# Two output banks in turn, full centred coordinates and shorter Newton steps in a recurrent attention kernel

**Profiler page.** How to read it: one execution, slowest core, us unless ns; L and a number is a source line. 1 busy time by engine, 2 the same in 40 slices (tenths; PEclk the granted TensorE clock), 3 DMA queues, 4 the chain that set the end, 5 groups by cost and what they waited for, 6 DMA issues and landing times.

```text
span 184.5 us, 3702 instructions; the slowest of 8 cores (177.8 to 184.5 us)
## 1 busy us (share of the span) xinstructions
PE 141.0 (76%) x1398; PEld 69.1 (37%) x1398; DVE 103.4 (56%) x367; ACT 102.0 (55%) x118; POOL 55.0 (30%) x113
## 2 busy tenths in 40 slices
PE   7989063795987748986986999798997699898620
PEld 7887021222433204333332334343462343334310
DVE  6875978598557654369288234624627543236310
ACT  2033154344479573677487236686868479997000
POOL 7543220604355741555338001201202612000000
PEclk9978855555699995798798559999999699999955
DMA  5893000220332242222312400020020112000000
GB/s 146 235 285 117 0 0 4 43 43 0 67 67 46 47 99 43 42 56 55 75 35 43 98 1 4 2 43 4 4 43 0 25 22 43 4 0 4 0 28 18
DMA packets 23271, 8.69 MB, mean 47 GB/s; under 512 B 20109, under 2 KB 22669, under 8 KB 23246
## 3 DMA queue, kind: packets, MB, share of 16 engines
q1 hardware_dynamic: 22958, 8.28, 19.0%
q10 hardware_dynamic: 288, 0.11, 0.2%
HBM read 3.60 MB, written 0.13 MB: 20 GB/s over the span
## 4 chain that ended last, share of the span: by engine, by line
PE 44%; DVE 31%; issue 10%; SPq 4%; POOL 3%; ACT 2%; DMA 1%; DVEq 0%; POOLq 0%; ACTq 0%
PE f_po L2384 17%; PE f_px L2384 16%; PE f_sc L2384 9%; SPq L1740 3%; DVE f_o_t L1989 2%; DVE f_qn L1975 2%; DVE f_vo L1766 2%; ACT f_e_sb L2364 2%; DMA f_q_own<-f_s_q 1%; SPq L1748 1%; DVE f_stat L1817 1%; DVE f_qko L1892 1%; DVE f_s L1709 1%; DVE f_tu L1717 1%; DVE f_rden L2003 1%
## 5 line engine op out<-in xcount | busy, mean ns | idle before, releaser
L2364 ACT ACTIVATE f_e_sb<-f_sc 128x1536 f32<-128x1536 f32 (+1 forms) x63 | 88.4, 1440 | 39.9 <-PE f_sc L2384 39.8
L2384 PE MATMUL f_po<-f_e_sb,f_vo 128*18 128x256 f32 (+3 forms) x560 | 42.5, 416 | 0.0
L2384 PE MATMUL f_sc<-f_q_oth,f_k_oth 32*128 32x256 f16 x280 | 21.5, 282 | 2.4 <-ACT f_e_sb L2364 2.2
L2384 PE MATMUL f_px<-f_late_s,f_o_t 128*128 128x160 f32 (+3 forms) x80 | 16.4, 333 | 8.7 <-DVE f_o_t L1989 8.3
L2384 PEld LDWEIGHTS f_po<-f_e_sb,f_vo 128*18 128x18 f32 (+3 forms) x560 | 13.4, 105 | 18.3 <-issue 9.7
L2384 PE MATMUL f_px<-f_w_oth,f_xt 128*128 128x300 f32 x24 | 12.8, 624 | 7.0 <-DVE f_q_own L1938 2.8
L2384 PEld LDWEIGHTS f_px<-f_late_s,f_o_t 128*128 128x128 f32 x80 | 12.5, 216 | 14.2 <-issue 10.5
L1707 POOL CAST f_s_q<-f_qn 128x280 f16<-128x280 f32 (+1 forms) x16 | 8.2, 510 | 31.8 <-DVE f_qn L1975 31.8
L2384 PEld LDWEIGHTS f_sc<-f_q_oth,f_k_oth 32*128 32x128 f16 x280 | 7.4, 93 | 22.9 <-issue 12.2
L2003 DVE RECIPROCAL f_rden<-f_px 128x20 f32<-128x20 f32 (+1 forms) x20 | 5.4, 272 | 18.1 <-PE f_px L2384 18.1
L2384 PE MATMUL f_po<-f_e_sb,f_v 128*9 128x256 f32 (+2 forms) x192 | 15.5, 455 | 0.0
(11 more groups left out here) (224 smaller groups left out, 186.5 us busy)
## 6 DMA issues: line engine op xcount, KB each, us to landing
f_late_s<-in_late SPq DMA_DIRECT2D x1, 1008.0 KB, 12.1
f_x_sb<-in_x SPq DMA_DIRECT2D x2, 256.0 KB, 6.9
f_xt<-in_x_t SPq DMA_DIRECT2D x2, 256.0 KB, 8.3
f_x_sb<-in_x SPq DMA_DIRECT2D x1, 512.0 KB, 13.2
f_xt<-in_x_t SPq DMA_DIRECT2D x1, 512.0 KB, 14.0
f_q_oth<-f_s_q SPq DMA_TRANSPOSE x28, 2.4
f_k_oth<-f_s_k SPq DMA_TRANSPOSE x14, 2.4
f_wts_s<-in_wts SPq DMA_DIRECT2D x1, 192.0 KB, 2.8
```

The lines of the kernel that those rows point to most:

```text
L2364: act.activation(e_sb[:, i % LOTS, 0:n, :], sc[:, bank:bank + n, :], ACT.Exp, scale=1.0 / (Q_SCALE * K_SCALE)).then_inc(exp_done, 1)
L2384: return pe.matmul(out_, l, r, start=start, stop=stop)
```

**Starting point.**

- median of 3 runs (range): 185.02 us (184.98 to 187.31)
- profiled execution: 186.12 us
- its span, slowest core: 184.5 us
- busy, of the span: PE 76%, DVE 56%, ACT 55%, POOL 30%
- chain that ended last: PE 44%, DVE 31%, issue 10%, queue of transposes 4%, POOL 3%, ACT 2%
- in that chain, zeroing of `f_vo` at the start: 2%

**Reference program.**

```python
xn = layernorm(x)
q = (ln(xn, lna_w) @ Wq.T + bq) * sc;  kk = ln(xn, lnb_w) @ Wk.T * sc;  v = ln(xn, lnb_w) @ Wv.T + bv
for i in range(3):
    qp = qcur @ lq_w.T + lq_b;  kp = k @ lk_w.T + lk_b;  vp = v @ lv_w.T + lv_b
    sq = ln(qp, lnc_w) * rsqrt(temp);  sk = ln(kp, lnd_w)        # layernorm over 8 coordinates of a head
    out = softmax(sq @ sk.T / sqrt(8)) @ vp
    diff = mean(abs(out - prev))                                 # over the whole batch: sets window and stop
    qcur = qcur + out
s = attn_out @ Wo.T + bo
hot = argmax over 64 of ((xn @ m1) @ m2 + mb), for 8 blocks      # picks one column of w1, w2 in each block
g = silu(sum_j relu(xn . w1[:, j, hot_j]) * w2[j, hot_j] + b2)
y = x + s * g
```

**Patch.**

- The two banks become `pq`, and output units take turns in them (unit n in bank n % 2); a task goes to the bank that the running unit does not use. In a lot in which no unit ends, the pieces of output now come before the tasks.
- Each head's centred coordinates are all eight, instead of seven in an orthogonal basis. Query and key columns are weighted apart: two groups of projected columns instead of three (16 heads: 368 columns instead of 480; others: 250 instead of 300). A slot of 32 holds three float16 products of eight coordinates and the shift, instead of four of seven and the shift.
- A Newton step of the head norms takes three VectorE operations instead of four. The products of queries and keys with these norms move from VectorE to GpSimd, which also weights the keys.
- Norms of token rows: VectorE keeps the statistics, ScalarE guesses by logarithm and exponential, GpSimd takes one Newton step. Before, VectorE took three steps from an integer guess for all but the first four tiles.
- The front is reordered: VectorE no longer zeroes `vo` (GpSimd does, in parts), block matrices are made on GpSimd, loads are split in four groups.
- The order of the steps and the lots in which tasks, sums, guesses and norms stand are new.

```diff
-CD = HD - 1
+CD = HD
...
-STEPS = [(0, 0), (0, 1), (0, 2), (0, 3), (1, 0), (1, 1), (0, 4), (1, 2), (0, 5), (1, 3), (0, 6), (0, 7),
+STEPS = [(0, 0), (0, 1), (0, 2), (0, 3), (0, 4), (1, 0), (1, 1), (0, 5), (1, 2), (0, 6), (1, 3), (0, 7),
          (1, 4), (1, 5), (1, 6), (1, 7), (2, 0)]
...
+def in_front(i):
+
+    return any(UNIT_SET[n] == i for n in range(len(O_UNITS)))
+
+
+def walk():
+
+    unit, issued, banks, before = -1, 0, {}, {}
+    for i in range(LOTS_ALL):
+        work = [("piece", c) for c in PIECES_AT.get(i, [])]
+        tasks = [("task", task) for task in TASKS_AT[i]]
+        for kind, what in tasks + work if in_front(i) else work + tasks:
+            if kind == "task":
+                banks[what] = (unit + 1) % 2
+                issued += 1
+            elif PIECES[what][0] != unit:
+                unit = PIECES[what][0]
+                before[unit] = issued
+    for task in TAIL:
+        banks[task] = (unit + 1) % 2
+    return banks, before
+
+
+BANK_OF, TASKS_BEFORE = walk()
...
+SUMS_AT = {i: [(0, b) for b, at in BASE_AT.items() if at + 1 == i]
+           + [u for u, at in UPDATE_AT.items() if at + 2 == i] for i in range(LOTS_ALL)}
+GUESSES_AT = {i: [(0, b) for b, at in BASE_AT.items() if at + 1 == i]
+              + [u for u, at in UPDATE_AT.items() if at + 1 == i] for i in range(LOTS_ALL)}
+NORMS_AT = {i: [(0, b) for b, at in BASE_AT.items() if at + 3 == i]
+            + [u for u, at in UPDATE_AT.items() if at + 4 == i] for i in range(LOTS_ALL)}
...
-        WQK, WKW, WV = 2 * H * CD, H * CD, H * VW
-        OQK, OV = 3 * OH * CD, OH * VW
+        WQK, WV = 2 * H * CD, H * VW
+        OQK, OV = 2 * OH * CD, OH * VW
...
+        def query_parts(v):
+
+            return slots(v)[:, :, 0:4 * CD].rearrange("p m (a z) -> p m a z", a=2)[:, :, :, 0:CD], slots(v)[:, :, CD:2 * CD]
+
+        def key_parts(v):
+
+            return slots(v)[:, :, 0:2 * CD].rearrange("p m (a z) -> p m a z", a=2), slots(v)[:, :, 2 * CD:3 * CD]
...
-            high, low = slots[:, :, :, 0, :], slots[:, :, :, 1, :]
-            twice = values.rearrange("p (m c) -> p m c", c=CD).unsqueeze(2).to_broadcast([P, high.shape[1], 2, CD])
-            steps.done(eng.tensor_copy(high, twice))
+            high, low = parts
+            values = heads_in(values)
+            steps.done(eng.tensor_copy(high, values.unsqueeze(2).to_broadcast([P, high.shape[1], 2, CD])))
             steps.wait()
-            return eng.tensor_tensor(low, twice, high, ALU.subtract)
-
-        def refine(steps, v, h, y, t, n):
-
-            eng = steps.eng
-            steps.done(eng.tensor_scalar(h, v, -0.5 / n, -0.5 * EPS, ALU.mult, ALU.add))
+            return eng.tensor_tensor(low, values, high[:, :, 0, :], ALU.subtract)
...
+        def refine_rows(steps, group):
+
+            eng, some = steps.eng, rows_of(group)
+            y, v, t = rows_y[:, some], rows_v[:, some], rows_t[:, some]
+            steps.done(eng.tensor_scalar(v, v, -0.5, None, ALU.mult))
             steps.done(eng.tensor_tensor(t, y, y, ALU.mult))
             steps.wait()
-            steps.done(eng.tensor_tensor(t, t, h, ALU.mult))
+            steps.done(eng.tensor_tensor(t, t, v, ALU.mult))
             steps.wait()
-            steps.done(eng.scalar_tensor_tensor(y, t, 1.5, y, ALU.add, ALU.mult))
+            steps.done(eng.tensor_scalar(t, t, 1.5, None, ALU.add))
             steps.wait()
+            return eng.tensor_tensor(y, y, t, ALU.mult)
...
+            evict_qk(0)
+            evict_qk(1)
+            dve.wait_ge(own_squared, 2)
+            dve.tensor_reduce(var0[:, :], sq0[:, :, :, :].rearrange("p a q (h c) -> p (a q h) c", c=CD), AX_X, ALU.add)\
+               .then_inc(own_var, 1)
+            row_stats(1)
+            evict_values(0, sc[:, 0, 0:WV])
+            evict_values(1, sc[:, 2, 0:WV])
+
+            def refine(which_ends, v, y, t):
+
+                high, low = (ends[:, i, which_ends:which_ends + 1] for i in range(2))
+                steps.done(dve.scalar_tensor_tensor(t, y, high, y, ALU.mult, ALU.mult))
+                steps.wait()
+                steps.done(dve.scalar_tensor_tensor(t, v, float(HD) * EPS, t, ALU.add, ALU.mult))
+                steps.wait()
+                return dve.scalar_tensor_tensor(y, t, low, y, ALU.subtract, ALU.mult)
...
+            split_queries(0, 1)
+            split_queries(1, 2)
             copy_own(0)
-            evict_first(3, sc[:, 5, :])
+            split_queries(2, 4)
             copy_own(1)
-
...
-            def normed(which):
+            evict_first(2)
+            evict_first(3)
+
+            def variance(which):
+
                 r, b = which
-                nh, qi = heads_of(b), QUERIES.index(which)
-                if r == 0:
-                    dve.wait_ge(guessed, b)
-                    of = base_buffer(b)
-                    refine(steps, *(v[:, of, :, :, :] for v in (varo, ho, yo, to)), HD)
-                    y = yo[:, of, 0, :, :].rearrange("p q h -> p (q h)")
-                else:
-                    n = UPDATES.index(which)
-                    dve.wait_ge(u_guessed, n + 1)
-                    refine(steps, *(v[:, n % 2, 0:QT * nh] for v in (varu, hu, yu, tu)), HD)
-                    y = yu[:, n % 2, 0:QT * nh]
-                if qi >= 2:
-                    dve.wait_ge(q_split, qi - 1)
-                dve.scalar_tensor_tensor(qn[:, qi % 2, 0:QT * nh * CD], columns(b, 0), tsq[:, r:r + 1],
-                                         y.unsqueeze(2).to_broadcast([P, QT * nh, CD]), ALU.mult, ALU.mult)\
-                   .then_inc(qn_ready, 1)
-                if r == 0:
-                    if b >= 3:
-                        dve.wait_ge(k_split, b - 2)
-                    dve.tensor_tensor(kn[:, b % 2, :], columns(b, 2), yo[:, of, 1, :, :].rearrange("p q h -> p (q h)")
-                                      .unsqueeze(2).to_broadcast([P, QT * nh, CD]), ALU.mult)\
-                       .then_inc(kn_ready, 1)
+                v, _, _, _ = moments(which)
+                dve.wait_ge(squared, SUMMED.index(which) + 1)
+                n = UPDATES.index(which) % 2 if r else (b - 1) % 2
+                squares = squ[:, n, 0:QT * heads_of(b) * CD] if r else sqo[:, n, :, :, :].rearrange("p a q x -> p (a q x)")
+                dve.tensor_reduce(v, heads_in(squares), AX_X, ALU.add).then_inc(var_ready, 1)
+
+            def refine_norms(which):
+                r, b = which
+                v, _, y, t = moments(which)
+                dve.wait_ge(guessed, NORMED.index(which) + 1)
+                refine(r, v, y, t).then_inc(refined, 1)
...
+                dve.tensor_copy(o_t[:, n % 2, :], pq[:, n % 2, 0:T]).then_inc(o_copied, 1)
...
-            for i in range(max(TASKS_AT) + 1):
-                for which in NORMS_AT.get(i, []):
-                    normed(which)
+            for i in range(LOTS_ALL):
                 if i == 0:
                     copy_own(2)
-                    variance(1)
-                    dve.wait_ge(x_in[1], 16)
-                    row_stats(slice(2 * QT, 4 * QT))
-                    row_scales(slice(2 * QT, 4 * QT))
+                    variance((0, 1))
+                    row_stats(2)
                 if i == 1:
                     copy_own(3)
-                    normed((0, 1))
+                    refine_norms((0, 1))
...
-                if i == 20:
-                    own_normed_rows()
-                if i == OWN_AT["rs", 0] + 3:
-                    silu()
+                for which in NORMS_AT[i]:
+                    refine_norms(which)
                 for task in TASKS_AT[i]:
                     consume(task)
-                for b, at in BASE_AT.items():
-                    if at + SUM_LAG == i:
-                        variance(b)
-                for u, at in UPDATE_AT.items():
-                    if at + SUM_LAG == i:
-                        variance_of(u)
+                for which in SUMS_AT[i]:
+                    variance(which)
                 for n, at in UNIT_SET.items():
                     if at == i:
                         output_out(n)
                 for task in TASKS_AT[i]:
                     if task[0] == "t":
                         difference(task[1])
+                if i == 3:
+                    row_stats(3)
+                if i == OWN_AT["x", 0] - 2:
+                    own_normed_rows()
...
+                kw = heads_in(columns(b, 1))
+                steps.done(pool.tensor_tensor(kw, kw, row_weights(QT * OH), ALU.mult))
+
+            def normed(which):
                 r, b = which
-                qi, nh = QUERIES.index(which), heads_of(b)
-                pool.wait_ge(qn_ready, qi + 1)
+                qi, m = QUERIES.index(which), QT * heads_of(b)
+                _, _, y, _ = moments(which)
+                values = qn[:, qi % 2, 0:m * CD]
+                pool.wait_ge(refined, qi + 1)
+                steps.wait()
```

(108 more changed lines are left out.)

667 lines of the change are left out of this document (308 added, 359 removed).

**After the run.** New time over old: 1.029, so slower.

The changed kernel took 190.97 us (median of 4, 189.42 to 192.52) against 185.22 us: the ratio is 1.029, with a 95% interval of 1.016 to 1.041. It is slower, by some 3%, and outside the forecast range of 165 to 181 us; whether by more than 2% the interval leaves open. Executions of a kernel fall into a fast and a slow state, ratios and their intervals compare fast ones alone, and the profiled execution of the changed kernel is the slowest of its four and counts as slow.

What follows compares the result with a forecast made beforehand. In the lots TensorE was taken to bind, partly by its work and partly by short waits for VectorE. Gains and loss of 6 + 6 + 2 + 1 - 3 = 12 us gave 173 us, range 165 to 181.

Steps and rivals of the forecast that it cites:

- The front gives about 6 us: Before the lots: Newton steps moved off VectorE 4 us, earlier variance about 1.4 us, zeroing of others' values perhaps 1 us.
- Newton steps of the token rows: In the front: with these steps on ScalarE and GpSimd, 4 us back from ScalarE's 5.52 us idle before the third exponential.
- earlier sum of squares: In the front: the variance at 18.41, behind two evictions and the shift's small operations, can start about 1.4 us sooner.
- Two banks and the new order give 6 of 12.4 us of waits: In the lots: TensorE's waits of 8.3 us behind an output's copy and 4.1 us behind evictions of values shrink by 6.
- One more step between the rounds gives 2 us of the wait for turned queries: Between the rounds: TensorE's wait of 3.1 us for turned queries goes with one more step, a gain of 2 us.
- Narrower projections give 1 us: In the projections: fewer projected columns give a gain of 1 us.
- GpSimd's longer chain costs 3 us: From an output to the next query: products on GpSimd grow its 39.1 us by about half and lengthen the chain, charged 3 us.
- The way to the other side: At 16 changes of step: late queries, TensorE waits some 1.5 us each, lower clock; 24 us against 15, about 190; slower 0.06.
- The gains are 15 us: Whole kernel: front 6 us, banks and order 6, one more step between rounds 2, narrower projections 1, before the 3 us charge.

**Why the prediction was wrong.**

The forecast was 173 us, by 15 us of gains and 3 us of loss. The kernel took 191.0 us (ratio 1.029, interval 1.016 to 1.041).

**The main cause.** The way from a finished unit to the next round's query became longer: the update comes one lot later, the sum of its squares one lot behind the guess that needs it in ScalarE's order, the refinement and split one lot later too, and the products with the norms moved to GpSimd, which now does the update, the square, the product and the split. With these distances and the products put back as before and the rest of the change kept, the kernel took 171.5 us: 19.5 us less than changed, and 0.920 (0.913 to 0.928) of the kernel before. The parts overlap. With the guess alone moved to its sum it took 182.1 us, with the products alone back on VectorE 181.4 us, with all distances short but the products on GpSimd 177.7 us. GpSimd's share of the chain that ended last rose from 3% to 22% with the change; it was 21% with the guess alone moved and 3% with the products alone back on VectorE.

**How so small a chain costs that much.** One product takes 0.46 us on GpSimd (128x160) and 0.33 us on VectorE, and all 23 that moved differ by some 3 us in sum (an estimate from their durations), so the instructions do not make 9 us. They delay exponentials; TensorE stands still for a microsecond or two; and its clock is then granted at the lower of its levels, 1.2 instead of 2.4 GHz, in the lots for 3 to 14 us at a time. Over the eight profiled cores the changed kernel has TensorE busy for 141.2 us (median), against 133.7 us with only the products put back, for the same 1374 matmuls; the time in which it is not busy differs by 1.3 us (44.8 and 43.5). Against the kernel before, busy time grew by 4.6 us (136.6) with 24 matmuls fewer, at a mean clock of 0.812 instead of 0.853, and the idle time stayed (44.2). So in the profiled execution the low clock is nearly all by which the spans grew (4.1 us in the median, 181.1 to 185.2). That is the slowest of four executions; in the other three the clock was 0.82 to 0.85 and the median span 182.7 to 184.3 us, so the low clock's part is smaller there.

Some 2 us of the 5.8 that the kernel lost are outside of all this: the time of an execution was 3.2 to 4.9 us above its longest span in the changed kernel and 1.6 to 2.6 us in the kernel before, and why stays open.

That a pause goes ahead of the low clock shows at three places of the lots, in all eight cores of the changed kernel. TensorE stood for 2.6 us up to 62 to 65 us and for 1.8 us up to 96 to 99 us, both for an exponential behind a guess whose sum of squares came late, and for 1.8 us up to 149 to 157 us for turned queries. On the slowest core VectorE waited 0.5 and 0.6 us for the square at the first two, which GpSimd had behind products and splits. The clock fell at the first and third place in all eight cores (within 2 us of the pause's end) and at the second in six. With the products alone on VectorE the second pause was 1.1 us and no core lost the clock there; with the guess alone moved there was no second pause, and no core lost it there either. The fall near the third place stayed in all eight cores with either of these alone; with the short distances that pause was gone, and no core lost the clock there.

From 58 us to 24 us before its end a core stood at the lower clock for 20.4 us in the changed kernel (median of eight), 13.7 in the kernel before, 12.0 with the guess moved, 10.3 with the products on VectorE, 5.2 with short distances and 0 with both put back. In the tail it is the same. In the kernel with short distances TensorE paused 1.2 us for the mean, and seven of eight cores did the last unit's 32 matmuls slowly (3.64 us on the slowest core); with the sum for the mean moved away it was 2.1 us, and the time fell from 177.7 to 174.1 us. A pause is not enough by itself: two cores kept the clock after the 1.8 us at 96 to 99 us, and in the kernel before six of eight kept it after 1.8 us of waiting at 98 to 102 us. What decides between them is not shown.

The Trainium skill, "TensorE: Matmul & The Clock Gate", section "What's actually happening", has a throttled default that activity releases; by that rule waits are paid twice, once as idle time and once as slow matmuls behind them. The runs agree, where the clock fell: matmuls of the last unit 114 ns apart after a pause (3.64 us / 32), 66 ns without.

**Point by point.**

- *The front gives about 6 us.* Right in the sum, wrong in its parts, so in part by luck. The third exponential started at 29.02 instead of 35.25 us, 6.2 us sooner. Of this the forecast had 4 us from the Newton steps of the token rows, between the first exponential and the third; that stretch went from 9.3 to 9.0 us. It had 1.4 us from an earlier sum of squares, which started at 12.52 instead of 18.41, 5.9 us sooner, and the first exponential at 20.05 instead of 25.91.
- *Two banks and the new order give 6 of 12.4 us of waits.* Right in the waits: those for copies of outputs and evictions of values fell to 6.9 us, by 5.5. But ScalarE's and TensorE's waits for each other took their place (TensorE for exponentials from 2.2 to 10.1 us).
- *One more step between the rounds gives 2 us of the wait for turned queries.* Wrong in the end: the wait of 3.1 us at the first change of round is gone, but one of 1.8 us came up at a later step, and 3.5 us for turned keys.
- *Narrower projections give 1 us.* Not measured apart; busy time cannot show it under a changed clock.
- *GpSimd's longer chain costs 3 us.* This is the step that failed, the term that was mis-sized. The products alone, the part that the forecast named, cost 9.6 us in the changed kernel (6.2 with short distances); the longer distances in lots, to which the sum gave nothing, cost 13.3 us (191.0 to 177.7), of which 8.9 came back with the guess alone moved; all together cost 19.5. The forecast saw that GpSimd's work would grow by half (it grew by a third, 55.0 to 72.4 us in all) and priced its delay, but priced it as a delay alone. It did not read in the diff that guesses stand in one list at a lot ahead of the sums in another, on an engine that works in order, and it took the clock as it stood at 0.88.
- *The way to the other side: queries late at each of 16 steps by 1.5 us, the low clock more often, 190 us.* It names what happened in kind, and was given too little weight, 0.06. Its size is not what happened: 12 waits for exponentials made 10.1 us and one wait for turned queries 1.8. Its sum does not come out either, as 185 less 15 plus 24 is 194; that 190 is near the 191.0 measured is luck.
- *The gains are 15 us.* With the chain put back the kernel is 15.0 us faster than the kernel before beside it (186.4 and 171.5). That it agrees is luck in part: nearly all the gains that were forecast were waits and idle time, and in the profiled cores TensorE's idle time fell by 6.5 us (44.2 to 37.7) and its busy time by 7.4 (136.6 to 129.2, the clock from 0.853 to 0.875).

**What fell on the way.** ScalarE's wait of 19.0 us for sums looks like the loss, and is not by itself. In the kernel before, with the sum alone put behind the guess, that wait rose from 2.4 to 12.3 us, and the time stayed (ratio 0.991, 0.985 to 0.997): the exponentials then waited 8.4 us less for scores. In the changed kernel with the products alone put back it was still 18.1 us, and 9.6 us were gone. In the changed kernel it goes with one pause of TensorE of 1.8 us, which moving the guess removed, and with the lower clock behind it. Why the displacement is free in the kernel before stays open: doing a lot's tasks ahead of its pieces, the order of before, did not bring it back (193.1 us).

**What to carry to other kernels.**

Price a chain that feeds TensorE by what happens to its clock when it is late, not by the lengthened instructions: here 0.13 us per product became 6 to 10 us. When lists of work by lot are moved, check for every engine that works in order that the producer's lot is not behind the consumer's. To judge a wait, compare busy and idle time of TensorE apart, for the same matmuls: a longest wait in the table may be slack that has only changed its name.

**What the runs showed that was not expected.**

- Eight cores with the same program and the same pause did not fare alike: in the changed kernel, between 95 and 128 us, the mean clock was 0.69 on three cores and 0.84 to 0.95 on five. The slowest core was one of the three.
- In the same stretch, with the products put back, all eight cores held 1.00 together at 84 to 87% busy.
- A multiplication of 128x160 float32 values with a broadcast took 0.46 us on GpSimd and 0.33 us on VectorE, a ratio of 1.4. The Trainium skill, "GPSIMD Engine Reference", section 4.1, puts two-input operations at about 2x slower on GpSimd; the measurement decides here, and the move still did not pay.
- The time of an execution above its longest span differs by kernel: with the products alone back on VectorE it was 1.6 to 2.2 us, as in the kernel before (1.6 to 2.6), and in the changed kernel 3.2 to 4.9 us.
